# One buffer per group of rows in the output stage, loads of picks issued by two engines

## The edit

Nine buffers take the place of three, each with its own semaphore; the last is only one row deep. SyncE issues the loads of groups 0, 2, 4, 6 and 8 and ScalarE those of groups 1, 3, 5 and 7, all ahead of anything else that the two engines do in this stage but the load of `b2`. ScalarE's copies of `combT` come behind its 16 loads. VectorE's and TensorE's work is the same.

```diff
-    R, T, K = 3, m.NT, m.K
+    T, K = m.NT, m.K
     with Phase(nc, "out") as ph:
-        yg = [ph.sb(f"yg{r}", [RT, K, UT, D]) for r in range(R)]
-        y_in = [ph.sem(f"y_in{r}") for r in range(R)]
+        yg = [ph.sb(f"yg{g}", [RT, K, UT if g < B else 1, D]) for g in range(B + 1)]
+        y_in = [ph.sem(f"y_in{g}") for g in range(B + 1)]
...
+        def load(eng, g):
+            n, w = shape(g)
+            for k in range(K):
+                eng.dma_start(yg[g][0:n, k, 0:w], m.by_pick[k, UT * g * RT:UT * g * RT + w * n].rearrange(
+                    "(u p) d -> p u d", p=n)).then_inc(y_in[g], 16)
...
-                dve.wait_ge(y_in[g % R], 16 * K * (g // R + 1))
+                dve.wait_ge(y_in[g], 16 * K)
...
         @block.scalar
         def _(act):
+            for g in range(1, B, 2):
+                load(act, g)
             add_b2.copies(act)

         @block.sync
         def _(sp):
...
             add_b2.load(sp)
-            for g in range(R):
-                load(g)
+            for g in range(0, B + 1, 2):
+                load(sp, g)
             for g in range(B + 1):
                 sp.wait_ge(added, g + 1)
...
-                if g + R <= B:
-                    load(g + R)
             sp.wait_ge(stored, 16 * (B + 1))
```

More of the change, by code:

```diff
@@ L1476, in _ @@
                 dve.wait_ge(add_b2.b_done, g + 1)
-                dve.wait_ge(y_in[g % R], 16 * K * (g // R + 1))
+                dve.wait_ge(y_in[g], 16 * K)
                 for k in range(K - 1):
-                    own(V.tensor_tensor(rows, rows, yg[g % R][0:n, k, 0:w], ALU.add))
-                V.tensor_tensor(rows, rows, yg[g % R][0:n, K - 1, 0:w], ALU.add).then_inc(added, 1)
+                    own(V.tensor_tensor(rows, rows, yg[g][0:n, k, 0:w], ALU.add))
+                V.tensor_tensor(rows, rows, yg[g][0:n, K - 1, 0:w], ALU.add).then_inc(added, 1)
         @block.tensor
```

## The program it belongs to

```python
vals, idx = jax.lax.top_k(gf, K)                      # K = 4
w = jax.nn.softmax(vals, axis=-1)
combine = jnp.zeros((T, E)).at[jnp.arange(T)[:, None], idx].add(w)
...
hw = h * combine[:, :, None]
out = jnp.einsum('tef,ehf->th', hw, w2) + combine @ b2
return x + out.reshape(B, S, H)
```

## Baseline

| | before |
|---|---|
| median of three runs | 1923.28 us |
| the profiled execution's own time | 1924.53 us |
| its span | 1922.7 us |
| output stage, from its first issue of a DMA to the end of the span | 1884.39 to 1922.7 us |
| VectorE busy in 1884.4 to 1922.7 us | 29.02 us |
| DMA share and rate in 1884.4 to 1922.7 us | 0.82, 276 GB/s |
| TensorE's granted clock in 1884.4 to 1922.7 us | 0.54 |

### Its profile

The page is one execution under the profiler, slowest core; times in us unless marked ns, Lnnn a source line. Parts: engine busy times, 40 slices in busy tenths (PEclk is TensorE's granted clock), DMA queues, the critical chain, the costliest instruction groups (busy, mean ns, idle before and its releaser), DMA issues. The chain is left out here.

```text
span 1922.7 us, 38463 instructions
## 1 busy us (share of the span) xinstructions
PE 1379.7 (72%) x13394; PEld 1172.6 (61%) x13395; DVE 1074.3 (56%) x3392; ACT 639.4 (33%) x1582; POOL 621.5 (32%) x637
## 2 busy tenths in 40 slices
PE   0438796992979994652886525999984168999993
PEld 0438574771769993541775414777774158999982
DVE  8982445336423342741359953677715765666666
ACT  0001232110424442100477723666603033444430
POOL 5440000000537765410630011211011076777760
PEclk9996797996569997766898857999975578999995
DMA  1000001002048884432225668445301407788856
GB/s 48 1 1 23 1 1 38 24 17 86 1 138 258 262 248 112 112 101 85 59 76 250 262 251 253 139 148 181 95 1 45 185 1 240 254 257 260 247 150 220
DMA packets 136970, 246.52 MB, mean 128 GB/s; under 512 B 34867, under 2 KB 104011, under 8 KB 134533
## 3 DMA queue, kind: packets, MB, share of 16 engines
q1 hardware_dynamic: 108420, 208.71, 33.3%
q0 software_dynamic: 28416, 36.06, 6.0%
HBM read 186.59 MB, written 70.37 MB: 134 GB/s over the span
## 5 line engine op out<-in xcount | busy, mean ns | idle before, releaser
L1780 PE MATMUL bi_ps<-bi_pos,bi_spread 64*32 64x128 f32 x4128 | 142.5, 295 | 87.5 <-ACT bi_spread L1790 47.4
L1279 POOL DMA_INDIRECT ex_xg<-moe_rows,moe_idcols x160 | 171.8, 1074 | 91.2 <-ACT ex_y L1371 64.9
L1780 PEld LDWEIGHTS bi_ps<-bi_pos,bi_spread 64*32 64x32 f32 x4128 | 122.5, 117 | 107.7 <-ACT bi_spread L1790 57.3
L1285 POOL DMA_INDIRECT moe_picked<-ex_y,moe_tocols x160 | 162.5, 1016 | 61.4 <-issue 46.6
L1314 PE MATMUL ex_pg<-ex_xT,ex_w 128*128 128x128 f32 x1280 | 171.5, 278 | 0.0
L1314 PE MATMUL ex_pl<-ex_xT,ex_w 128*128 128x128 f32 x1280 | 170.7, 277 | 0.0
L1326 PE MATMUL ex_py<-moe_wd,ex_mid 128*128 x640 | 164.8, 380 | 1.2 <-DVE ex_mid L1418 0.7
L1314 PEld LDWEIGHTS ex_pg<-ex_xT,ex_w 128*128 128x128 f32 x1280 | 158.2, 194 | 0.1
L1314 PEld LDWEIGHTS ex_pl<-ex_xT,ex_w 128*128 128x128 f32 x1280 | 157.5, 194 | 0.0
L2209 ACT ACTIVATE a_pr<-a_sc,a_nm 128x257 f32<-128x257 f32 x256 | 115.5, 500 | 103.6 <-DVE a_nm L2165 103.4
L418 PE MATMUL s_ps<-s_x,s_q 64*64 64x32 f32 x1024 | 66.4, 311 | 104.9 <-DVEq L366 103.6
(11 more groups left out here) (361 smaller groups left out, 2849.0 us busy)
## 6 DMA issues: line engine op xcount, KB each, us to landing
ex_w<-in_m_w SPq DMA_DIRECT2D x160, 515.0 KB
a_bt<-attn_bias SPq DMA_DIRECT2D x64, 516.0 KB, 5.9
attn_bias<-bi_T SPq DMA_DIRECT2D x14, 2322.0 KB
out_yg<-moe_picked SPq DMA_DIRECT2D x32, 256.0 KB
pj_yg<-moe_picked POOLq DMA_DIRECT2D x24, 258.0 KB
moe_wd<-in_m_down SPq DMA_DIRECT2D x1, 3840.0 KB, 12.0
ex_xg<-moe_rows,moe_idcols POOLq DMA_INDIRECT x160
moe_picked<-ex_y,moe_tocols POOLq DMA_INDIRECT x160, 3.8
```

Of the source, the lines that this page charges most:

```text
L1279: nc.gpsimd.indirect_dma_start(xg[t % R][:], None, m.table, bass.IndirectOffsetOnAxis(idcols[:, t:t + 1], 0), bounds_check=m.NTOK - 1, oob ...
L1285: nc.gpsimd.indirect_dma_start(m.picked, bass.IndirectOffsetOnAxis(tocols[:, t:t + 1], 0), y[t % RY][:], None, bounds_check=m.K * m.NTOK - ...
L1780: last = nc.tensor.matmul(ps[s % 4][g * MB:(g + 1) * MB, i // 3, (i % 3) * NBK:(i % 3 + 1) * NBK], spread[s % 2][rw, c, i], pos[rw, table, ...
```

## Forecast, written ahead of the run

The prediction took VectorE to bound the last stage, about 38 of 1923 us. Late copies add 6.4 us and a shorter wait saves 0.3 us, about 6 us in sum: 1929.5 us, range 1921 to 1937.

## Measured

Slower: a run takes 0.91% more time than it did.

The changed kernel takes 1939.04 us (median of 4 runs, 1936.89 to 1942.3), the kernel before in the same comparison 1921.22 us. The ratio is 1.0091 with a 95% interval of 1.0056 to 1.0126: slower by 11 to 24 us. The likeliest case of the prediction was 1929.5 us with 1937 us as its upper end.

A forecast was written before the change was run, and what follows sets the result against it.

The forecast's parts named there:

- likeliest case: Whole kernel: first add of a pick 6.4 us later, 0.3 us of waiting saved, about 6 us slower, 1929.5 us.
- VectorE bounds the stage, so buffers can gain at most about 0.9 us: Last stage: VectorE runs almost back to back; its waits for loaded picks, all that buffers could remove, sum to 0.9 us.
- The copies behind the loads lie on the path: Start of last stage: ScalarE issues 16 loads before five copies of combT, delaying the first add of a pick 6.4 us.
- Sixteen issues on ScalarE take about 8 us: Start of last stage: at SyncE's 469 ns an issue, ScalarE's 16 loads run from 1884.4 to 1892.5 us.
- the case of a queue that holds its issuer: ScalarE's loads: 16 outstanding on one queue hold it until bytes move; copies up to 15 us later still, about 1944 us.
- First copy to VectorE's first add of b2 in 3.7 us: Last stage: VectorE's first add of b2 hangs on all five copies and follows the first by 3.7 us, as before.
- Later groups arrive as fast as VectorE adds them: Last stage, picks: after the first 2 MB have landed, later groups arrive at VectorE's pace of 3.5 us each.

## Review

### Why the prediction was wrong

**The main cause.** The time was lost because ScalarE's five copies of combT, the transposed weights that TensorE multiplies with b2, stand behind its 16 loads, and these loads took 14.6 us to issue. TensorE's products with b2, and with them VectorE's first add, hang on the copies, and VectorE sets the end of the stage. The first copy came 14.67 us into the output stage instead of 1.19 us; that is 13.48 us of the 13.64 us by which the stage grew between the two traces. Three runs show that it is the late copies and not the loads: with all 36 loads issued up front by SyncE alone the stage took 38.30 us, against 38.31 us in the kernel before, and the whole kernel 0.9989 of the time before (0.9969 to 1.001); with the kernel before left as it is and only its copies made 7.6 us late, the stage grew by 8.8 us; with the copies put ahead of ScalarE's loads in the changed kernel, the first add of a pick was back at 6.51 us into the stage (6.20 us in the kernel before), although ScalarE's issues were no faster there.

**VectorE bounds the stage, so buffers can gain at most about 0.9 us: right.** VectorE was busy for 29.02 us in the stage before and after. The two waits for picks, 0.59 and 0.35 us, are gone in the changed kernel, which gave back 0.55 and 0.34 us. The first of them went because VectorE comes late and not because of the buffers: with nine buffers and all loads issued by SyncE, one wait of 0.80 us before the first add remains and the second is gone.

**The copies behind the loads lie on the path: right.** The prediction named this chain and gave it the whole loss. It said that VectorE's first add of b2 hangs on all five copies, which is too many: in the kernel before, TensorE's products with b2 begin at 1888.14 us, while the last two copies run from 1888.08 to 1888.82 us. The sum took the stretch as it was measured, so nothing in it changes.

**Sixteen issues on ScalarE take about 8 us: the step that failed.** The prediction took the 0.47 us that an issue cost on SyncE in the kernel before, where 12 loads were asked for at the start by one engine, and used it for two engines that ask for 36. The measured term is 14.61 us. Single issues began at 0.45 to 0.54 us and grew to 1.25 to 1.60 us; over the last five, ScalarE's queue admits 256 KB every 1.36 us and SyncE's every 1.48 us, together 370 GB/s, and the DMA engines moved 377 GB/s in that stretch. The runs fit an issuer that is held once too many loads have not drained yet. With a quarter of the bytes in as many loads from the same two engines the 16 issues took 8.25 us, none longer than 0.493 us; with full loads but ScalarE issuing alone they took 9.29 us. So neither the number of the issues nor their simultaneity is slow; it is full loads that are asked for faster than they drain. Two engines come to that point sooner than one, and then share one pace: with all 36 loads issued by SyncE alone, the first eight took 0.42 to 0.47 us and the last full ones followed one another every 0.72 us, 364 GB/s.

The prediction had seen both halves. It wrote that the DMA engines were already at 363 to 371 GB/s, and used this only for the arrival of the data. It told the case of a queue that holds its issuer, with up to 15 us more and 1944 us, as a side case outside its range; the issues came to 6.6 us more than the 8 us. The trace of before puts the 8 us in doubt: two engines at 0.47 us for 256 KB ask for about 1100 GB/s, three times what the DMA engines moved. An estimate of the upper end from the same rows is 22.7 us, in which 16 full loads of each engine drain at 370 GB/s; the 14.61 us lie between 8 and 22.7 us. The exact size stands in no row of before, where the first 12 loads in a row from one engine were not held (0.42 to 0.47 us each).

The Trainium skill, page "DMA: Bandwidth & Descriptors", section "Issuing engines are not separate DMA queues", says that DMAs of different engines run on the same 16 DMA engines, and that issuing from several engines at once only saves issue time. The first half agrees with these traces: 377 to 383 GB/s with two issuers, 368 to 383 GB/s with SyncE alone issuing all 36 loads. The saving was small: 36 loads took 18.3 us to issue from two engines (1883.16 to 1901.43 us) and 21.34 us from SyncE alone, and the second issuer paid for these 3 us with 14.6 us of its own time.

The Trainium skill, page "Perfetto Trace Analysis", section 'What "DMA-bound" means', says that the slice on the issuing sequencer's track is descriptor generation, not data movement. Here the measurement decides otherwise for a held queue: loads of the same rows took at most 0.493 us throughout with a quarter of the bytes, but grew from 0.45 us to 1.25 us and more with all of them, so the record of an issue can contain time spent on waiting for data to drain.

**First copy to VectorE's first add of b2 in 3.7 us: 1.05 us short.** It took 4.78 us. Of the 1.05 us, 0.93 us lie in TensorE's first products with b2, from their start to VectorE's add. In the kernel before these took 1.17 us (1888.14 to 1889.31 us) at a granted clock of 1.00, the level of 2.4 GHz; TensorE had been busy almost without a pause since 1884.50 us. In the changed kernel they took 2.10 us (1900.50 to 1902.60 us) at 0.50, the level of 1.2 GHz, after TensorE had stood idle for 13.3 us and worked again for 2.0 us. With copies made late in the kernel before, the stretch was 4.76 us too (1889.34 to 1894.10 us), again at a clock of 0.50. The lateness of the copies thus cost about 1 us more than itself. The clock was not changed by itself in any run.

**Later groups arrive as fast as VectorE adds them: right for the changed kernel, but only because it is late.** With the copies put ahead of ScalarE's loads, VectorE waited 4.65 us for group 1, which ScalarE asked for after SyncE had put in loads of later groups, and the kernel took 1.0028 (1.0011 to 1.0045) of the time before. Even without the late copies, dividing the groups between two queues cost time, as ScalarE could ask for its groups only after the copies.

**What stays open.** Timed again, the changed kernel was slower by a ratio of 1.0083 (1.0061 to 1.0106), 16 us; the stage accounts for 13.6 to 13.9 us. The remaining 2 us lie inside the interval and belong to no row. At how many loads or bytes a queue begins to hold its issuer, and whether the two queues share that limit, wasn't isolated. It is no fixed count of loads: the first issue longer than 0.6 us was the twelfth load of the two engines together in the changed kernel, the ninth with SyncE alone issuing all 36, and the third (a single one, 0.94 us) with ScalarE alone issuing the first 16.

### What to carry to other kernels

Issuing a DMA costs the issuing engine its short price only until too many loads are waiting to drain: here 0.47 us for 256 KB, and 1.25 us or more after about ten loads on each of two queues. Beyond that, the engine's later work waits for the data of others. So put an engine's short work that others hang on ahead of its loads, or give the loads to an engine with nothing else to do, and compare the bytes asked for in each microsecond with the rate that the profile shows before multiplying a count by the price of one issue. Before adding buffers, read how long the consumer really waits: here it was 0.9 us in all.

### What the runs showed of the hardware that was not expected

- The same instruction, a load of 256 KB, took 0.45 us to issue at the start of a stage and up to 1.60 us on ScalarE and 1.69 us on SyncE once both queues were filled; at that point the DMA share was 1.09.
- Loads with pieces of 256 bytes instead of 1024 kept the DMA engines at a share of 0.91 while they moved only 203 GB/s (the window 1880.40 to 1888.70 us of the run with a quarter of the bytes), against 1.09 and 377 GB/s with full rows.
- Forty-four copies of 128x128 back to back on ScalarE took 8.88 us, 0.20 us each, where about 0.31 us had been reckoned with.
